# Decoder layer on one Trainium2 core: the gathered rows' numbers, the query bias and two key projections move behind the first batch's attention features

## The chip, the cores and the metric

The kernel runs on one core of one Trainium2 chip. The metric is the time of one execution in device microseconds (us); the median of several executions is given. Engines are named as in the profile: PE (TensorE, matmul) and PEld (its weight loads), DVE (VectorE), ACT (ScalarE), POOL (GpSimd), SP (SyncE, which issues most of the transfers).

## The reference

A decoder layer with three blocks, each followed by a residual sum and a layer norm, over x of 8 batches x 256 rows x 256 features:

```python
# A: linear attention with positive random features, 16 heads of 16, 64 features
phi(x) = exp(x@proj - max(x@proj)) * exp(-0.5*|x|^2) + EPS
num = phiQ @ (phiK^T V);  den = phiQ . sum(phiK);  x1 = ln(x + (num/den) @ Wo + bo)
# B: cross attention on ctx (8 x 77 x 256) with rotary angles on q and k
k = rope(ctx @ Wk^T + bk);  q = rope(x1 @ Wq^T + bq);  x2 = ln(x1 + softmax(q k^T) v @ Wo^T + bo)
# C: a gated feed-forward on every row, and a mixture of 8 experts on 512 gathered rows
x_moe = x2[index_b, index_t]
...
final_out = shared_out.at[index_b, index_t].set(shared_moe_out + expert_moe_out)
```

## The kernel before

**Stages.** A batch goes through stage A (linear attention), stage B (cross attention) and stage C (feed-forward). The stages are pipelined over the batches: `steps` calls `step(a, b, c)` with stage A of batch i, stage B of batch i-1 and stage C of batch i-2. The first step, `step(0, None, None)`, has stage A of batch 0 alone; the second, `step(1, 0, None)`, has A of batch 1 and B of batch 0. After the last batch a stage D gathers 512 rows of x2, runs the experts and scatters the results.

**Order of work.** Each engine has its own written-out list of instructions, in order, with waits on semaphores; there is no planner. Whatever stands ahead in an engine's list is finished ahead.

**Preparations.** Work that is done once stands among the first two steps, written on each engine as `pre_...` or `prep_...`:

- `prep_numbers` (L1410, DVE) turns the index tables into row numbers: 14 dependent instructions, each waiting for the one before by `index_link`. It waits for the two transfers of `index_loads` (L1335, L1336; the second one spreads 4 KB over 128 partitions, 512 KB in all).
- `prep_same` (L1434, DVE), `prep_rows` (L1368, POOL) and `prep_targets` (L1438, DVE) find rows that are named twice. `prep_same` reads `row_to`, which `prep_numbers` writes.
- `pre_queries` (L981, DVE) makes the rotated query bias `rbqT` in four instructions; it waits for `cst` (the tables) and `cols`. The result is read in the second step.
- `pre_keys(i)`, i = 0 to 3: PE multiplies a quarter of the context by two weights (L369, 8 matmuls of 308 columns, into the same two banks each time), DVE adds a bias and multiplies by the tables (L991, two instructions), POOL adds the two halves (L1155). The banks are shared, so PE's `pre_keys(i)` for i > 0 waits until `pre_dve` has reached 2 + 2i, that is until DVE has done `pre_keys(i-1)`. `pre_dve` counts two instructions of `pre_queries` and two of each `pre_keys`.

**Stage A in the first step.** PE projects keys and queries (`kq_proj`), then `features(0,0)`, `norms(0)`, `features(0,1)`, `values(0)`, `features(0,2)`, `features(0,3)`, then four pieces of `kv` (keys times values) and `features_T(0,0)`, the transposes of the query features. DVE handles each feature quarter by `f_maximum` (L911) and `f_subtract` (L917, L923), after a copy of the norms (L1041). `values` waits for `f_subtract(0,0)`, whose bank it takes. `features_T(0,0)` waits, in the first step, until `pre_dve` has reached 2 + 8 (L719), that is until DVE's `pre_keys(3)` is done; it writes the banks that the keys used. The second step's work on PE begins right behind it.

**DVE's list in the first step, before:** `prep_numbers`, a memset of `pr`'s pad, `pre_queries`, `f_maximum(0)`, norms copy, `f_subtract(0)`, `f_maximum(1)`, `f_subtract(1)`, `pre_keys(0)`, `f_maximum(2)`, `f_subtract(2)`, `f_maximum(3)`, `f_subtract(3)`, `pre_keys(1)`, `prep_same`, `pre_keys(2)`, `pre_keys(3)`, `prep_targets`, then `norm_a`, which waits for the second step's numerators.

Of the kernel before, what the change touches and what calls it, by code (L numbers as in the profile page):

```python
# [46 lines left out]
HALF = DC * 4 * LK  # L47
# [18 lines left out]
C_COSK = C_REV + NE  # L66
# [5 lines left out]
C_END = C_SINQ + TT * D  # L72
# [42 lines left out]
def decoder_layer(nc, g, out):  # L115
    ctx = ExitStack()
    with ctx:
# [26 lines left out]
        cst = sb("cst", [P, C_END])  # L144
# [144 lines left out]
        @block.sync  # L289
        def _(sp):  # L290
            def load_rows(b):
                sp.dma_start(xrow[:], g["x"][b].rearrange("(t p) d -> p t d", p=P)).then_inc(xrow_loaded, 16)

            def load_x(b):
                sp.dma_start(xT[:], g["xT"][b]).then_inc(xT_loaded, 16)

            def place_values(b):

                after(sp, av_mm, 4, b - 1, 4)
                for h, row, at, key, n in PIECES:  # L300
                    values = vx[key:key + n, b, :, h, :] if isinstance(b, int) else \
                        vx[key:key + n, bass.ds(b, 1), :, h, :].rearrange("k b c e -> k (b c) e")
                    sp.dma_start(vbd[row:row + n, :, at:at + DK], values).then_inc(vbd_in, 16)

            sp.dma_start(w["ak"], g["w_ak"]).then_inc(L["qkw"], 16)
            load_x(0)
            sp.dma_start(w["aq"], g["w_aq"]).then_inc(L["qkw"], 16)
            D_.index_loads(sp)
            sp.dma_start(w["av"], g["w_av"]).then_inc(L["va"], 16)
            load_rows(0)  # L310
            sp.dma_start(ctxT[:], g["ctxT"]).then_inc(L["ctx"], 16)
            sp.dma_start(w["xk"], g["w_xk"]).then_inc(L["kx"], 16)
            sp.dma_start(w["xkr"], g["w_xkr"]).then_inc(L["kx"], 16)
            sp.dma_start(w["ao"], g["w_ao"]).then_inc(L["oa"], 16)
            sp.dma_start(bo_a[:], g["bo_a"].to_broadcast([P, D])).then_inc(L["oa"], 16)
            sp.dma_start(w["xv"], g["w_xv"]).then_inc(L["vx"], 16)
            sp.dma_start(w["xq"], g["w_xq"]).then_inc(L["xq"], 16)
            sp.dma_start(w["xo"], g["w_xo"]).then_inc(L["xo"], 16)
            sp.dma_start(w["s12"], g["w_s12"]).then_inc(L["ffn"], 16)
            sp.dma_start(w3s[:], g["w3s"]).then_inc(L["ffn"], 16)  # L320
            D_.loads(sp)

            def step(a, b, c):
                more = a is not None and not (isinstance(a, int) and a == B - 1)
                if b is not None:
                    if isinstance(b, int) and b == 0:
                        sp.wait_ge(L["vbd"], 16)
                        sp.wait_ge(pre_act, 1)
                    if isinstance(b, int) and b == 1:
                        sp.wait_ge(pre_act, B // 2)  # L330
                    place_values(b)
                if more:
                    after(sp, v_mm, 1, a, 1)
                    load_x(a + 1)
                if c is not None:
                    after(sp, x2_s, TT, c, TT)
                    sp.dma_start(x2_dram.rearrange("(b t p) d -> b p t d", b=B, p=P)[c], x2[:]).then_inc(x2_stored, 16)
                if more:
                    after(sp, xb_done, 1, a, 1)
                    load_rows(a + 1)  # L340
                if c is not None:
                    after(sp, y3_sum, TT, c, TT)
                    sp.dma_start(y3_dram.rearrange("(b t p) d -> b p t d", b=B, p=P)[c], y3[:]).then_inc(y3_stored, 16)
                    after(sp, x3_s, TT, c, TT)
                    sp.dma_start(out[c].rearrange("(t p) d -> p t d", p=P), x3[:]).then_inc(out_stored, 16)

            step(0, None, None)
            step(1, 0, None)
            step(2, 1, 0)
            with sp.Fori(3, B - 1) as i:  # L350
                step(i, i - 1, i - 2)
            step(B - 1, B - 2, B - 3)
            step(None, B - 1, B - 2)
            step(None, None, B - 1)
            D_.more_loads(sp)
            sp.wait_ge(x2_stored, 16 * B)
            sp.wait_ge(out_stored, 16 * B)

        @block.tensor
        def _(pe):  # L360
# [8 lines left out]
            def pre_keys(i):  # L369

                n, c, hb = CT // 2, i // 2, i % 2
                if i == 0:
                    pe.wait_ge(L["ctx"], 16)
                    pe.wait_ge(L["kx"], 32)
                    pe.wait_ge(L["cols"], 32)
                    pe.wait_ge(n_out, 1)
                else:
                    pe.wait_ge(pre_dve, 2 + 2 * i)
                for r, name in enumerate(("xk", "xkr")):
                    last = project(pre_banks[r][:, 0:n], lambda d: w[name][:, d, c * P:(c + 1) * P],  # L380
                                   lambda d: ctxT[:, d, hb * n:(hb + 1) * n], DC)
                last.then_inc(pre_pe, 1)
# [126 lines left out]
            def step(a, b, c):  # L509
# [138 lines left out]
                if A:  # L648
                    after(pe, f_sub, 4, a, 1)
                    if first:  # L650
                        pe.wait_ge(L["va"], 16)
                    values(a)
                    if first:
                        pre_keys(0)
                    if Bb:
                        after(pe, x1T_out, 1, b, 1)
                    if Cc:
                        after(pe, obT_out, 1, c, 1)
                    elif second:
                        pe.wait_ge(pre_dve, 12)  # L660
                    features(a, 2)
                    after(pe, f_sub, 4, a, 2)
                    features(a, 3)
                    if first:
                        pre_keys(1)
                if Bb:
                    after(pe, rope_s, 1, b, 1)
# [92 lines left out]
        def _(act):  # L760
# [134 lines left out]
            act.dma_start(cst[:, 0:C_COSK], g["cst"][:, 0:C_COSK]).then_inc(L["cst"], 16)  # L895
            act.dma_start(cols[:], g["cols"]).then_inc(L["cols"], 16)
            act.dma_start(rows[:], g["rows"]).then_inc(L["cols"], 16)
            act.dma_start(vbd[:], g["vbd"]).then_inc(L["vbd"], 16)
            act.dma_start(cst[:, C_COSK:C_END], g["cst"][:, C_COSK:C_END]).then_inc(L["tables"], 16)
            act.wait_ge(L["cols"], 32)  # L900
            steps(act, step)
            D_.scalar(act)
# [2 lines left out]
        def _(dve):  # L905
# [75 lines left out]
            def pre_queries():  # L981
                dve.wait_ge(L["tables"], 16)
                dve.wait_ge(L["cols"], 32)
                for c in range(DC):
                    tsc(rq_tmp[:, c, :], cosT, cols[:, BQ + c:BQ + c + 1], None, ALU.mult).then_inc(pre_dve, 1)
                dve.wait_ge(pre_dve, 2)
                for c in range(DC):
                    stt(out=rbqT[:, c, :], in0=sinT, scalar=cols[:, BQR + c:BQR + c + 1], in1=rq_tmp[:, c, :],
                        op0=ALU.mult, op1=ALU.add)

            def pre_keys(i):  # L991
                c, hb = i // 2, i % 2
                n = B // 2
                dve.wait_ge(pre_pe, i + 1)
                if i >= 2:
                    dve.wait_ge(pre_pool, i - 1)
                for r, (bias, table) in enumerate(((BK, cosk), (BKR, sink))):
                    stt(out=ktt[:, hb, r, :].rearrange("p (b k) -> p b k", k=LK),
                        in0=pre_banks[r][:, 0:n * LK].rearrange("p (b k) -> p b k", k=LK),
                        scalar=cols[:, bias + c:bias + c + 1], in1=table.unsqueeze(1).to_broadcast([P, n, LK]),  # L1000
                        op0=ALU.add, op1=ALU.mult).then_inc(pre_dve, 1)

            def pre_bias():
                dve.wait_ge(pre_pe, 4 + 4 + 1)
                nc.vector.tensor_copy(bo_b[:], bias_bank[:, 0:D]).then_inc(pre_dve, 1)
                nc.vector.tensor_copy(c3_s[:], bias_bank[:, D:2 * D]).then_inc(pre_dve, 1)
# [5 lines left out]
            def step(a, b, c):  # L1012
# [33 lines left out]
                    f_subtract(a, 1)  # L1046
                if second:
                    pre_centered()
                if first:
                    pre_keys(0)  # L1050
                if Cc:
                    after(dve, wx_mm, 1, c, 1)
                    after(dve, x1b_s, 1, c, 1)
# [43 lines left out]
                if A:  # L1097
                    f_subtract(a, 3)
                if first:
                    pre_keys(1)  # L1100
                    D_.prep_same(dve)
                    pre_keys(2)
                    pre_keys(3)
                    D_.prep_targets(dve)
# [28 lines left out]
                    after(dve, out_stored, 16, c - 1, 16)  # L1133
                    normalize(c, y3, mv3, rs3, rs3_s, x3, x3_s)

            D_.prep_numbers(dve)
            nc.vector.memset(pr[:, :, HALF:], 0.0).then_inc(pads, 1)
            pre_queries()
            steps(dve, step)
            D_.vector(dve)  # L1140

# [651 lines left out]
```

## Time and profile before

| | us |
|---|---|
| median of 3 executions | 471.44 (471.28 to 472.08) |
| profiled execution, its own time | 472.24 |
| its span, first to last instruction | 470.5 |
| DVE's first instruction starts | 11.82 |
| PE idle ahead of `values(0)` | 8.72 |
| `features_T(0,0)` starts on PE | 45.00 |

The profiled execution is one of its own; its time is 0.80 us (0.17%) over the median, and 1.74 us of it lie outside the span. Times inside the profile count from the span's start. A row of the timeline merges equal instructions in a row: start, duration, engine, line, what it writes and reads, and in brackets how long its engine had been idle and what released it.

### The profile page before, as it was taken

How to read it: one execution, taken by the hardware profiler on the slowest of the kernel's cores; microseconds unless marked ns; L12 is line 12 of the kernel's file. 1: busy time of each engine (PE TensorE's matmuls, PEld its weight loads, DVE VectorE, ACT ScalarE, POOL GpSimd, SP SyncE). 2: the span in 40 equal slices, each digit the busy share in tenths (PEclk: the TensorE clock that was granted, in tenths of full speed). 3: DMA queues.
4: the chain of work that ended last, by engine and by line, in shares of the span. 5: the costliest groups of instructions: out<-in, count | busy, mean ns of one | idle time of the engine just before them, and what ended most of it. 6: DMA issues, size and time to landing. Idle time of an engine off the chain costs nothing.

```text
span 470.5 us, 8040 instructions
## 1 busy us (share of the span) xinstructions
PE 423.2 (90%) x2594; PEld 337.5 (72%) x2594; DVE 322.3 (68%) x704; ACT 171.3 (36%) x263; POOL 111.9 (24%) x169
## 2 busy tenths in 40 slices
PE   5397998999999999999999999999999955999980
PEld 4266866898798789879878987987885734465650
DVE  0977269748957985895797589579856533268783
ACT  2042314634552553455255345525632501122210
POOL 2005025002121211212121121212122115332225
PEclk9789999999999999999999999999999976799986
DMA  8910001000120102012010201201001002311000
GB/s 285 361 32 1 25 5 46 0 2 7 46 68 5 49 1 67 6 46 67 3 49 0 67 6 46 67 3 26 22 26 27 25 30 81 89 46 45 22 0 24
DMA packets 26592, 21.46 MB, mean 46 GB/s; under 512 B 13441, under 2 KB 22153, under 8 KB 26442
## 3 DMA queue, kind: packets, MB, share of 16 engines
q1 hardware_dynamic: 25272, 18.36, 13.2%
q0 software_dynamic: 576, 1.31, 1.1%
q10 hardware_dynamic: 722, 1.52, 0.9%
q8 instruction: 11, 0.18, 0.2%
q14 instruction: 11, 0.09, 0.1%
HBM read 13.99 MB, written 6.82 MB: 44 GB/s over the span
## 4 chain that ended last, share of the span: by engine, by line
PE 80%; DVE 8%; issue 5%; DMA 3%; POOL 1%; ACT 1%; SPq 0%; DVEq 0%; ACTq 0%; POOLq 0%
PE psum L362 58%; PE psum L1527 6%; PE psum L495 4%; PE psum L470 3%; PE psum L456 3%; PE psum L1553 2%; DMA idx_int<-in_idx_rows 2%; PE psum L672 1%; DVE fmax L911 1%; DVE pr L1680 1%; DVE shift L917 1%; DMA pr<-x_rows,src_row 1%; PE psum L1392 1%; POOL out L1499 1%; PE psum L1548 1%
## 5 line engine op out<-in xcount | busy, mean ns | idle before, releaser
L1148 POOL TENSOR_SCALAR rs<-mv 128x2 f32<-128x2 f32 x24 | 4.6, 192 | 174.3 <-issue 148.3
L781 ACT ACTIVATE phi<-phi 128x1024 f32<-128x1024 f32 x32 | 33.6, 1051 | 29.0 <-DVE phi L923 29.0
L362 PEld LDWEIGHTS psum<-vbd,prT 128*128 128x128 f32 x320 | 37.8, 191 | 5.8 <-issue 4.5
L362 PE MATMUL psum<-vbd,prT 128*128 128x68 f32 (+1 forms) x320 | 40.0, 277 | 0.1
L923 DVE TENSOR_TENSOR phi<-psum,shift 128x1024 f32<-128x1024 f32 x32 | 39.2, 1224 | 1.1
L911 DVE TENSOR_REDUCE fmax<-psum 128x16 f32<-128x1024 f32 x32 | 39.0, 1219 | 0.6 <-PE psum L362 0.3
L362 PE MATMUL psum<-xT,weights 128*128 128x256 f32 x128 | 33.2, 408 | 5.0 <-DMA xT<-in_xT 5.0
L362 PEld LDWEIGHTS psum<-va,phi 128*128 128x128 f32 x256 | 31.5, 191 | 4.4 <-issue 3.3
L362 PE MATMUL psum<-projbd,qk 64*128 64x256 f32 x256 | 34.4, 396 | 0.1
L362 PE MATMUL psum<-va,phi 128*128 128x96 f32 x256 | 33.9, 277 | 0.0
L1527 PE MATMUL psum<-sq,w 128*128 128x512 f32 x64 | 32.0, 646 | 0.7 <-ACT sq L1575 0.7
L762 ACT ACTIVATE prT<-psum 128x512 f32<-128x512 f32 x40 | 23.0, 598 | 25.9 <-PE psum L495 25.9
L362 PEld LDWEIGHTS psum<-xT,weights 128*128 128x128 f32 x128 | 25.7, 207 | 8.7 <-issue 4.9
L362 PE MATMUL psum<-kvbd,phiqT 128*128 128x96 f32 x256 | 29.7, 274 | 0.0
L362 PEld LDWEIGHTS psum<-kvbd,phiqT 128*128 128x128 f32 x256 | 29.2, 192 | 0.0
L362 PEld LDWEIGHTS psum<-projbd,qk 64*128 64x128 f32 x256 | 22.6, 186 | 9.0 <-issue 6.7
L932 DVE TENSOR_REDUCE smax<-psum 128x8 f32<-128x616 f32 x32 | 25.3, 791 | 4.5 <-PE psum L362 4.5
L937 DVE TENSOR_TENSOR pr<-psum,smax 128x616 f32<-128x616 f32 x32 | 25.5, 796 | 2.3 <-DVE smax L932 1.4
L790 ACT ACTIVATE pr<-pr 128x616 f32<-128x616 f32 x32 | 22.9, 715 | 8.3 <-DVE pr L937 8.3
L762 ACT ACTIVATE obT<-psum 128x512 f32<-128x512 f32 x8 | 4.8, 597 | 58.0 <-PE psum L470 58.0
L362 PE MATMUL psum<-ktbd,qT 64*128 64x308 f32 x128 | 25.0, 469 | 0.4 <-issue 0.4
L362 PE MATMUL psum<-weights,xT 128*128 128x256 f32 x64 | 16.9, 411 | 8.7 <-DVE phi L923 8.7
(186 smaller groups left out, 829.2 us busy)
## 6 DMA issues: line engine op xcount, KB each, us to landing
xT<-in_xT SPq DMA_DIRECT2D x8, 256.0 KB, 2.8
xrow<-in_x SPq DMA_DIRECT2D x8, 256.0 KB, 2.9
w<-in_w_units SPq DMA_DIRECT2D x8, 256.0 KB, 2.7
x_rows<-x SPq DMA_DIRECT2D x8, 256.0 KB, 2.7
y_rows<-y SPq DMA_DIRECT2D x8, 256.0 KB, 3.0
out<-x SPq DMA_DIRECT2D x8, 256.0 KB, 2.1
w_units<-in_w_units SPq DMA_DIRECT2D x1, 1024.0 KB
cst<-in_cst ACTq DMA_DIRECT2D x1, 845.0 KB, 7.8
```

The lines of the kernel that those rows point to most:

```text
L362: return nc.tensor.matmul(o, l, r, start=start, stop=stop)
L456: last = nc.tensor.transpose(ft_banks[:, p * P:(p + 1) * P], phi[:, 1, t, p * P:(p + 1) * P], ident)
L470: last = nc.tensor.transpose(dst[:, (t * DC + c) * P:(t * DC + c + 1) * P], src[:, t, c * P:(c + 1) * P], ident)
L495: last = nc.tensor.transpose(p_banks[g][:, j * P:(j + 1) * P], pr[:, n // KC, n % KC * P:(n % KC + 1) * P], ident)
L762: return nc.scalar.activation(o, i, ACT.Copy, scale=s)
L781: nc.scalar.activation(f, f, ACT.Exp).then_inc(f_exp, 1)
L790: nc.scalar.activation(pr[:, u, 0:HALF], pr[:, u, 0:HALF], ACT.Exp, scale=SCALE).then_inc(s_exp, 1)
L911: nc.vector.tensor_reduce(fmax[:, u, :], f_banks[u][:].rearrange("p (h m) -> p h m", m=M), AX_X, ALU.max).then_inc(f_max, 1)
L923: tt(phi[:, u // 2, u % 2, :].rearrange("p (h m) -> p h m", m=M), f_banks[u][:].rearrange("p (h m) -> p h m", m=M), shift[:, u, :].unsquee ...
L932: nc.vector.tensor_reduce(smax[:, u, :].rearrange("p (s j) -> p s j", s=2), banks(s_banks[u][:]), AX_X, ALU.max).then_inc(s_max, 1)
L937: tt(pr[:, u, 0:HALF].rearrange("p (s j k) -> p s j k", s=2, k=LK), banks(s_banks[u][:]), smax[:, u, :].rearrange("p (s j) -> p s j", s=2) ...
L1527: last = mm(H_[k][:, r * NM:(r + 1) * NM], self.w12[k][:, r, c, :], self.xgT[:, c, :], start=c == 0, stop=c == DC - 1)
```

## The change

In the first step, on DVE, `prep_numbers` with the memset and `pre_queries` leave the head of the list; `pre_keys(0)` leaves its place behind `f_subtract(1)`. All three stand behind `f_subtract(3)` now, in the order `pre_queries`, `pre_keys(0)`, `pre_keys(1)`, `prep_numbers` and memset, and then as before `prep_same`, `pre_keys(2)`, `pre_keys(3)`, `prep_targets`. On PE, `pre_keys(0)` moves from behind `values(0)` to behind `features(0,3)`, right ahead of `pre_keys(1)`. On SP, the two index transfers move from behind the queries' weights to behind the weights `w_xv`, past eight other transfers. On ACT's queue, the second part of the tables goes ahead of `vbd`.

```diff
@@ sync
             load_x(0)
             sp.dma_start(w["aq"], g["w_aq"]).then_inc(L["qkw"], 16)
-            D_.index_loads(sp)
             sp.dma_start(w["av"], g["w_av"]).then_inc(L["va"], 16)
 ...
             sp.dma_start(w["xv"], g["w_xv"]).then_inc(L["vx"], 16)
+            D_.index_loads(sp)
             sp.dma_start(w["xq"], g["w_xq"]).then_inc(L["xq"], 16)
@@ tensor, step
                     values(a)
-                    if first:
-                        pre_keys(0)
 ...
                     features(a, 3)
                     if first:
+                        pre_keys(0)
                         pre_keys(1)
@@ scalar
+            act.dma_start(cst[:, C_COSK:C_END], g["cst"][:, C_COSK:C_END]).then_inc(L["tables"], 16)
             act.dma_start(vbd[:], g["vbd"]).then_inc(L["vbd"], 16)
-            act.dma_start(cst[:, C_COSK:C_END], g["cst"][:, C_COSK:C_END]).then_inc(L["tables"], 16)
@@ vector
+            def pre_numbers():
+
+                D_.prep_numbers(dve)
+                nc.vector.memset(pr[:, :, HALF:], 0.0).then_inc(pads, 1)
+
 ...
-                if first:
-                    pre_keys(0)
 ...
                     f_subtract(a, 3)
                 if first:
+                    pre_queries()
+                    pre_keys(0)
                     pre_keys(1)
+                    pre_numbers()
                     D_.prep_same(dve)
                     pre_keys(2)
                     pre_keys(3)
 ...
-            D_.prep_numbers(dve)
-            nc.vector.memset(pr[:, :, HALF:], 0.0).then_inc(pads, 1)
-            pre_queries()
             steps(dve, step)
```

## Rows read from the trace of the kernel before

**Rows 1.** The page, shares of the chain that ended last.

```profile
PE 80%; DVE 8%; issue 5%; DMA 3%; POOL 1%; ACT 1%; SPq 0%; DVEq 0%; ACTq 0%; POOLq 0%
```

**Rows 2.** The same chain in order of time: start us, us, what; first 110 us.

```profile
2.92 8.88 DMA idx_int<-in_idx_rows
...
21.80 1.14 DVE fmax L911
...
45.00 1.09 PE psum L456 x8
```

**Rows 3.** Timeline of DVE, 11 to 51 us.

```profile
11.82 0.70 DVE L1414 CAST pr<-idx_int 128x1032 f32<-128x1032 int32 x1 [11.82 <-DMA idx_int<-in_idx_rows]
...
19.98 0.17 DVE L1429 CAST src_row<-pr 128x4 uint32<-128x4 f32 x1
...
20.29 0.60 DVE L985 TENSOR_SCALAR rq_tmp<-cst,cols 128x256 f32<-128x256 f32 x2
...
22.86 0.21 DVE L1041 COPY halfn<-psum 128x64 f32<-128x64 f32 x1
...
23.39 1.23 DVE L923 TENSOR_TENSOR phi<-psum,shift 128x1024 f32<-128x1024 f32 x1
...
25.99 1.23 DVE L923 TENSOR_TENSOR phi<-psum,shift 128x1024 f32<-128x1024 f32 x1
...
31.48 1.23 DVE L911 TENSOR_REDUCE fmax<-psum 128x16 f32<-128x1024 f32 x1
...
35.55 1.22 DVE L923 TENSOR_TENSOR phi<-psum,shift 128x1024 f32<-128x1024 f32 x1
...
37.59 0.48 DVE L1435 TENSOR_SCALAR qc<-row_to 128x512 f32<-128x512 f32 x1
...
40.46 0.97 DVE L998 SCALAR_TENSOR_TENSOR ktt<-psum,cols,cst 128x308 f32<-128x308 f32 x2
```

**Rows 4.** Timeline of the first 100 us, PE's matmuls.

```profile
12.88 2.00 PE L362 MATMUL psum<-cst,sq 128*128 128x96 f32 x16 [0.20 <-ACT qk L762]
...
14.80 1.14 PE L362 MATMUL psum<-projbd,qk 64*128 64x256 f32 x8
...
24.66 3.63 PE L362 MATMUL psum<-weights,xT 128*128 128x256 f32 x8 [8.72 <-DVE phi L923]
...
32.23 2.34 PE L362 MATMUL psum<-weights 128*128 128x308 f32 x8
...
34.41 1.92 PE L362 MATMUL psum<-va,phi 128*128 128x96 f32 x16
...
74.00 1.89 PE L362 MATMUL psum<-weights,xT 128*128 128x256 f32 x8
```

**Rows 5.** Stretches of the first step: length, engines' busy time, PEclk, DMA share, GB/s.

```profile
15.94:17.80 1.86, 0.00 (x0) 0.00 (x0) 1.76 (x4) 0.00 (x0) 0.00 (x0) 0.99 1.03 332
17.80:24.66 6.86, 0.00 (x0) 0.00 (x0) 6.46 (x15) 0.01 (x1) 0.00 (x0) 0.50 0.93 309
24.66:28.10 3.44, 3.44 (x8) 2.82 (x9) 2.48 (x3) 2.10 (x2) 0.00 (x0) 0.51 0.00 1
28.10:36.20 8.10, 8.10 (x49) 6.18 (x48) 5.57 (x8) 3.66 (x4) 0.85 (x1) 1.00 0.17 34
36.20:45.00 8.80, 6.33 (x34) 4.75 (x33) 6.27 (x12) 1.62 (x3) 4.63 (x6) 1.00 0.00 1
```

**Rows 6.** Timeline of PE behind the last batch, from 380 us.

```profile
386.99 1.11 PE L470 MATMUL psum<-cst,x 128*128 128x128 f32 x4 [3.85 <-DVE x L979]
```

**Rows 7.** Short stretches there, PE alone: length, busy, PEclk, DMA share, GB/s.

```profile
386.00:386.50 0.50, 0.00 (x0) 0.92 0.00 0
...
393.00:393.50 0.50, 0.00 (x0) 0.76 0.19 49
```

**Rows 8.** Timeline of SP's queue: issue of the last weights that `pre_keys(0)` needs.

```profile
5.88 0.67 SPq L313 DMA_DIRECT2D weights<-in_w_xkr  x1
```

**Rows 9.** DMA issues of the first 25 us: KB, us from issue to landing.

```profile
weights<-in_w_xkr SPq DMA_DIRECT2D x1, 256.0 KB, 10.2
```

## The prediction, made before the result was known

> **What bounds the kernel now.** I read the page's chain first: PE makes four fifths of it, DVE 8% [rows 1]. Batches overlap, so a shift of the second step's start reaches the end unless something later was waiting for an event that doesn't shift; the question is only when the second step starts. The chain in order of time says what sets that: the index table's transfer until 11.80 us, DVE's list from 11.82 on, and at 45.00 PE's `features_T(0,0)`, from where it is nearly all PE [rows 2]. The reader is to see that DVE, with PE waiting for it, sets the first 45 us. Then the timelines of DVE and PE [rows 3, 4] give each piece's length, and the clock of the stretches [rows 5 to 7] says what a pause of PE costs. The mark on which I do the whole sum is the start of `features_T(0,0)`: it waits until DVE's `pre_keys(3)` is done.
>
> **Why the first 8 us are really won.** Before, DVE spends 11.82 to 20.15 on the numbers, 0.14 on the memset, 20.29 to 21.80 on the query bias, and only then takes the first maximum, though PE's norms were done at 14.88 [rows 2, 3, 4]. Now DVE's first job is `f_maximum(0)`, which needs PE's features of about 12.7 and is done before the norms. Then:
> - Norms done 14.88. From the effective start of their copy (22.94, when the reduction of 1.14 us from 21.80 ends) to the end of the first subtraction (23.39 + 1.23 = 24.62) it was 1.68. With 0.07 for the wait: 16.63. Before 24.62, so 8.0 earlier.
> - Second quarter, 24.62 to 27.22 before, 2.60: done 19.23.
> - PE: `features(0,1)` ended at 15.94, so its pause ahead of `values` shrinks from 8.72 to 0.7. Before, the clock was at half (0.50, 1.2 GHz) from 17.80, and the eight value matmuls took 3.63; the same eight take 1.89 at full clock [rows 4, 5]. I take 1.89: values 16.67 to 18.56, `features(0,2)` 1.14 more, so DVE has the third quarter at about 19.65, a wait of 0.4.
> - Third and fourth quarters ran without a gap, 31.48 to 36.77, 5.29 [rows 3]: done 24.95. Before it was 36.77: 11.8 us earlier.
>
> **What it costs behind that.** DVE's list from there, with what PE has to do between:
> - `pre_queries` 1.51: 26.46. Its tables have landed long before.
> - `pre_keys(0)`: PE did its part at 20.8 to 23.1 (its last weights, issued at 5.88, landed 10.2 later at 16.1 even in the old order [rows 8, 9]). DVE's part 0.97: 27.43.
> - PE's `pre_keys(1)` may start only now, since `pre_keys(0)` used both banks: 2.34 at full clock [rows 4], then DVE 0.97: 30.8. Before, PE's part was hidden under the DVE work of the third quarter; the merging of the two key pieces uncovers it. Price: 2.3 us in which DVE idles.
> - The numbers and the memset, 8.33 + 0.14 with the gaps between: 39.3.
> - `prep_same`, 37.59 to 40.46, 2.87: 42.2.
> - `pre_keys(2)` on DVE 0.97: 43.1. PE has computed it at about 34 to 36 and finished `kv` near 37 (1.92 for two pieces [rows 4]); there is nothing more for it. Queued behind on PE is `pre_keys(3)`, which waits for exactly this, and behind it the whole second step.
> - PE's `pre_keys(3)` 2.34, DVE's 0.98, 0.06 of waits: `features_T(0,0)` at 46.6.
> So at full clock the mark lies 1.6 us later than 45.00. The instructions ahead of it are the same; DVE starts 0.9 later than before (12.7 against 11.82) and then waits 1.0 for the norms, 0.4 for the third quarter and 2.4 for each of two key pieces. The numbers have left a place where they held up everything for one where they hold up the last two key pieces, and with them PE.
>
> **The clock.** PE now has two pauses on this path instead of one: about 23.1 to 27.5 (4.3 us) ahead of `pre_keys(1)`, and about 37 to 43 (over 6 us) ahead of `pre_keys(3)`. Before, the granted clock was down 1.9 us after PE's last matmul in the pause of 8.72 and came back 3.4 us after it resumed [rows 5]; behind the last batch, a pause of 3.85 lowered it too, within its last 0.5 us before 386.5, and it stayed low until 393.2, 6.2 after the restart [rows 6, 7]. Shorter pauses between 36.20 and 45.00, 2.5 us in all, left it at 1.00 [rows 5]. So both new pauses should lower it. The eight key matmuls at half clock: 3.63 x 308/256 = 4.37, against 2.34, is 2.03 more each. Bounds for each: 0 (clock kept) to 2.03 (low to the end); with a return 3.4 us after the restart it is 1.6. I take 1.8 each, 3.6 in all. What is still at half clock behind `pre_keys(3)` (transposes and projections of the second step, on the path) is 0 to 1.5; by then 5.4 us have gone since the restart, between the two cases of 3.4 and 6.2, so I take 0.2.
>
> On this the Trainium skill ("TensorE: Matmul & The Clock Gate", HAM oscillation) says that waits for data, cut between short bursts of matmuls, put PE back to half clock burst after burst; by it both key pieces run low and the mark comes at about 50.4, without it at 46.6. The drop in the 8.72 pause agrees; the sum above stands on the rows alone.
>
> The sum for the mark is 46.6 + 3.6 + 0.2 = 50.4, that is 5.4 later than before. Ends: 46.6 (+1.6) and 46.6 + 4.06 + 1.5 = 52.2 (+7.2).
>
> **The other parts.** The two index transfers go past eight others; issued near 7.5 us, even with 12 us of landing they are there by 20, and are needed at 31: nothing. The transfers they leave behind come 1 to 1.5 us sooner; the only start that waits for one is the first projection (4.97), which was issued ahead of them: 0 to -0.3, I take 0. `vbd` behind the tables is needed first in the second step: nothing. POOL's `ktr` additions and the bias add `xb` come later with the mark and have over 10 us of cover. POOL's `ktr` of key piece 1 now meets the first instructions of the numbers rather than `prep_same` (where instructions after the first, of 0.48, took up to 1.06): the meeting changes place, 0 to +0.5 either way, I take 0.
>
> The Trainium skill ("TensorE: Matmul & The Clock Gate", Architectural detail) has VectorE as strictly in order, with no passing in its queue. By it the numbers hold up the two key pieces, as in my sum; could the keys pass, the mark would come near 40, as in the first rival. That rule speaks against this change; the rows only show instructions in their written order.
>
> **Result.** The profiled execution's own time of 472.24 gives 477.6; less its 0.80 over the median, 471.44 + 5.4 = 476.8.
>
> **Rivals.**
> 1. Faster: the numbers are hidden. If DVE reached `pre_keys(2)` no later than PE ends `kv`, some 37 us, PE would go straight on: `pre_keys(3)` 2.3 and 1.0 on DVE, mark at 40 to 41, time about 467. Place: DVE between key pieces 1 and 2. For it: the features are 11.8 us earlier. Against: numbers and `prep_same` are 11.3 us, PE has 6.2 us of other work there (two key pieces and `kv`). It decides if the former fell under the latter. 5%.
> 2. No change to be seen: later steps take it up, because something in the second step was waiting for an unshifted event, such as a load. Against: the chain from 45.00 on is PE work released by DVE or ACT. Needs nearly all of the 1.6 at kept clock. About 471.5. 5%.
> 3. Slower, clock kept in both pauses: +1.6, 473.0. For it: the short pauses after 36.20 kept it. 8%.
> 4. Slower, the clock low for one key piece only: +3.4 to +3.8, 475.0. For it: the first new pause is only 4.3 us. 20%.
> 5. My forecast, both low: 475.9 to 478.6. 62%.
>
> **Numbers.** The likeliest case gives 476.8, its own range 475.9 to 478.6. To hold 8 in 10 I add case 4 and, as the lower bound of the unknown clock, case 3: 473.0 to 478.6. Within 0.2% (0.9 us, about what a measurement here can tell) 5%; faster 5%; slower 90%.
>
> **What would show it.** In the profile after: the first maximum on DVE at about 12.7; the eight value matmuls at some 1.9 us instead of 3.63; the fourth subtraction ended near 25; DVE idle 2.3 to 4.4 us ahead of its `pre_keys(1)`; the numbers' first cast at 31 to 33; PE idle over 5 us ahead of `pre_keys(3)` with the granted clock at 0.5; `features_T(0,0)` near 50. From there on both traces should run in parallel to the end. I am wrong if that mark comes before 45, if the clock stays up, or if the distance from the mark to the end changes by more than 1 us.

## The result and the profile after

| | before | after |
|---|---|---|
| median, us | 471.44 (470.69 to 472.88, 5 runs) | 475.08 (474.76 to 475.28, 5 runs) |
| ratio | | 1.0071, 95% interval 1.0052 to 1.0090 |
| profiled execution, own time / span | 472.24 / 470.5 | 474.86 / 473.1 |
| `features_T(0,0)` starts (the mark) | 45.00 | 50.46 |
| from the mark to the last instruction | 425.5 | 422.6 |

The change makes the kernel slower by 0.7%, 3.6 us at the medians; the interval of the ratio lies clear of 1. The mark moved by 5.46 us, but in this pair of profiles 2.9 us came back behind it, after the last batch's attention.

DVE's timeline of the changed kernel answers to [rows 3]. The features came early as forecast, the numbers stand in their new place, and DVE waits 4.57 us for PE in two places:

```profile
12.73 1.23 DVE L910 TENSOR_REDUCE fmax<-psum 128x16 f32<-128x1024 f32 x1 [12.73 <-PE psum L362]
...
15.23 1.22 DVE L922 TENSOR_TENSOR phi<-psum,shift 128x1024 f32<-128x1024 f32 x1
...
23.68 1.22 DVE L922 TENSOR_TENSOR phi<-psum,shift 128x1024 f32<-128x1024 f32 x1
...
26.26 0.98 DVE L997 SCALAR_TENSOR_TENSOR ktt<-psum,cols,cst 128x308 f32<-128x308 f32 x2
...
31.80 0.98 DVE L997 SCALAR_TENSOR_TENSOR ktt<-psum,cols,cst 128x308 f32<-128x308 f32 x2 [4.57 <-PE psum L362]
32.71 0.69 DVE L1416 CAST pr<-idx_int 128x1032 f32<-128x1032 int32 x1
...
41.63 0.14 DVE L1005 MEMSET pr<- 128x96 f32 x1
...
43.88 0.97 DVE L997 SCALAR_TENSOR_TENSOR ktt<-psum,cols,cst 128x308 f32<-128x308 f32 x2
...
49.42 0.98 DVE L997 SCALAR_TENSOR_TENSOR ktt<-psum,cols,cst 128x308 f32<-128x308 f32 x2 [4.57 <-PE psum L362]
```

PE's timeline of the changed kernel answers to [rows 4]: the value matmuls run at full clock, and the two key pieces behind the pauses take 4.47 us instead of 2.3:

```profile
16.51 1.99 PE L362 MATMUL psum<-weights,xT 128*128 128x256 f32 x8 [0.79 <-DVE phi L922]
...
20.36 2.34 PE L362 MATMUL psum<-weights 128*128 128x308 f32 x8
...
27.29 4.47 PE L362 MATMUL psum<-weights 128*128 128x308 f32 x8 [4.59 <-DVE ktt L997]
...
33.82 2.27 PE L362 MATMUL psum<-weights 128*128 128x308 f32 x8
...
44.91 4.47 PE L362 MATMUL psum<-weights 128*128 128x308 f32 x8 [7.06 <-DVE ktt L997]
...
50.46 1.09 PE L456 MATMUL psum<-cst,phi 128*128 128x128 f32 x8 [1.08 <-DVE ktt L997]
```

Stretches of the changed kernel, with the columns of [rows 5], show the clock at half in both key pieces (0.50 in the first, 0.53 in the stretch of the second) and full again in the second step:

```profile
15.94:23.00 7.06, 6.19 (x32) 4.34 (x32) 6.36 (x8) 5.34 (x6) 0.00 (x0) 1.00 1.07 373
23.00:27.00 4.00, 0.00 (x0) 0.00 (x0) 3.90 (x9) 0.40 (x1) 0.00 (x0) 0.85 0.34 99
27.00:31.00 4.00, 3.71 (x7) 2.52 (x8) 0.24 (x1) 0.00 (x0) 0.83 (x1) 0.50 0.02 4
31.00:36.00 5.00, 5.00 (x27) 4.22 (x26) 4.06 (x7) 0.00 (x0) 1.22 (x1) 0.84 0.00 0
36.00:44.00 8.00, 1.84 (x17) 1.68 (x15) 7.61 (x16) 1.62 (x3) 1.86 (x3) 0.71 0.00 1
44.00:50.00 6.00, 4.47 (x8) 2.52 (x8) 1.43 (x4) 0.00 (x0) 1.79 (x3) 0.53 0.00 0
50.00:60.00 10.00, 9.54 (x68) 8.54 (x69) 5.17 (x13) 3.56 (x5) 2.72 (x4) 1.00 0.11 28
```

From the mark on, the two traces run in parallel: DVE's `oaT` copies start 5.46 us later for batch 0 (65.08 against 59.62) and 5.43 later for batch 7 (348.97 against 343.54). They part only in the tail, behind the last batch's attention. The timeline of the kernel before, at the last product with `w_xo`:

```profile
378.82 0.60 ACT L762 ACTIVATE obT<-psum 128x512 f32<-128x512 f32 x1 [4.20 <-PE psum L470]
...
379.46 3.68 PE L362 MATMUL psum<-weights,obT 128*128 128x256 f32 x8 [0.75 <-ACT obT L762]
...
400.83 6.70 PE L1527 MATMUL psum<-sq,w 128*128 128x512 f32 x8 [0.69 <-ACT sq L1575]
```

and of the changed kernel:

```profile
384.25 0.60 ACT L761 ACTIVATE obT<-psum 128x512 f32<-128x512 f32 x1 [4.20 <-PE psum L470]
...
384.90 1.99 PE L362 MATMUL psum<-weights,obT 128*128 128x256 f32 x8 [0.75 <-ACT obT L761]
...
404.66 5.38 PE L1529 MATMUL psum<-sq,w 128*128 128x512 f32 x8 [0.69 <-ACT sq L1577]
```

The product with `w_xo` has the same wait and the same matmuls, but runs at half clock before and at full clock after: 1.69 of the 2.9 us. Most of the rest is the first product on the gathered rows (L1527, in the changed kernel L1529), 6.70 against 5.38 us. Both begin at half clock (the mean over the product is 0.55 before and 0.68 after); the clock comes back sooner in the second.

### The profile page after: what moved, and what is told of

Its sections match the earlier page's. It is cut to its first block, busy times and chain, and to the rows that moved or that the text cites. A ratio compares the mean times of both kernels' runs of the same rounds, so it can differ in the third digit from the quotient of the medians.

```text
span 473.1 us, 8040 instructions
## 1 busy us (share of the span) xinstructions
PE 421.6 (89%) x2594; PEld 336.1 (71%) x2594; DVE 321.9 (68%) x704; ACT 171.3 (36%) x263; POOL 112.3 (24%) x169
## 4 chain that ended last, share of the span: by engine, by line
PE 81%; DVE 9%; issue 5%; DMA 2%; POOL 1%; ACT 1%; SPq 0%; DVEq 0%; ACTq 0%; POOLq 0%
PE psum L362 59%; PE psum L1529 6%; PE psum L495 4%; PE psum L470 3%; PE psum L456 3%; PE psum L1555 2%; PE psum L671 1%; DVE pr L1682 1%; DVE shift L916 1%; DMA xT<-in_xT 1%; DMA pr<-x_rows,src_row 1%; DVE ktt L997 1%; DVE fmax L910 1%; PE psum L1394 1%; POOL out L1501 1%
## 5 line engine op out<-in xcount | busy, mean ns | idle before, releaser
L362 PE MATMUL psum<-xT,weights 128*128 128x256 f32 x128 | 31.9, 396 | 5.3 <-DMA xT<-in_xT 5.3
L362 PE MATMUL psum<-weights 128*128 128x308 f32 (+1 forms) x64 | 21.0, 483 | 11.7 <-DVE ktt L997 11.7
L1529 PE MATMUL psum<-sq,w 128*128 128x512 f32 x64 | 30.6, 623 | 0.7 <-ACT sq L1577 0.7
L799 ACT ACTIVATE phiqT<-psum 128x1024 f32<-128x1024 f32 x16 | 16.3, 1021 | 29.4 <-PE psum L456 29.4
```

Of the source, the lines that this page charges most:

```text
L362: return nc.tensor.matmul(o, l, r, start=start, stop=stop)
L799: nc.scalar.activation(phiqT[:, t].rearrange("p q t -> p (q t)"), ft_banks[:], ACT.Copy, bias=EPS_PHI).then_inc(ft_out, 1)
L1529: last = mm(H_[k][:, r * NM:(r + 1) * NM], self.w12[k][:, r, c, :], self.xgT[:, c, :], start=c == 0, stop=c == DC - 1)
```

## The experiments

Besides the medians, each run is read by three numbers of its profile: the mark; the distance from the mark to the last batch's `obT` copy on ACT; and from there to the end (the tail; the spans it is taken from are given to 0.1 us). Ratios are to the kernel before, measured beside it on the same chip.

| run | median us | ratio (95%) | mark | mark to obT | tail |
|---|---|---|---|---|---|
| before, as shown | 471.44 | | 45.00 | 333.82 | 91.68 |
| `before_again` | 471.15 | 0.9997 (0.9984 to 1.0009) | 46.46 | 333.80 | 89.84 |
| after, as shown | 475.08 | 1.0071 (1.0052 to 1.0090) | 50.46 | 333.79 | 88.85 |
| `after_again` | 474.47 | 1.0089 (1.0055 to 1.0123) | 49.12 | 333.80 | 89.78 |
| `e1_loads` | 477.27 | 1.0129 (1.0099 to 1.0158) | 51.22 | 333.81 | 89.87 |
| `e2_lists` | 474.16 | 1.0083 (1.0056 to 1.0109) | 50.00 | 333.81 | 88.49 |
| `e3_numbers_first` | 476.52 | 1.0114 (1.0063 to 1.0166) | 51.12 | 333.80 | 90.18 |
| `e4_keys0_back` | 470.04 | 0.9969 (0.9954 to 0.9985) | 45.06 | 333.79 | 88.25 |
| `e5_numbers_late` | 465.57 | 0.9886 (0.9869 to 0.9902) | 39.66 | 333.82 | 89.92 |
| `e6_both` | 459.90 | 0.9752 (0.9722 to 0.9782) | 35.21 | 333.81 | 89.98 |
| `e7_filled` | 477.60 | 1.0135 (1.0116 to 1.0153) | 52.35 | 333.79 | 89.86 |
| `e8_filled_to_fit` | 471.41 | 1.0016 (1.0001 to 1.0031) | 45.91 | 333.82 | 89.97 |

The middle distance is the same within 0.03 us in all twelve. So the mark and the tail are all there is to explain.

**Only the transfers' order.** The kernel before with `index_loads` behind `w_xv` (shown) and the tables ahead of `vbd`:

```diff
-            D_.index_loads(sp)
 ...
             sp.dma_start(w["xv"], g["w_xv"]).then_inc(L["vx"], 16)
+            D_.index_loads(sp)
```

> The kernel before with only the order of the transfers changed (index tables behind w_xv, tables ahead of vbd); every engine's list stays. In the changed kernel the index rows landed at 18.2 us instead of 11.8. Theory (the order of the transfers only follows the new lists and has no worth of its own): here the numbers at DVE's head wait for them, so DVE starts 6.4 us later and features_T(0,0) comes 6 to 7 us later than 45.0, at 51 to 52; time 475 to 478. Rival (the sooner weights speed the front up): the mark at or before 45 and the time within 0.5 us of before or under it.

The numbers' cast started at 17.57 instead of 11.82, 5.75 us later, and the mark came at 51.22; the time was 477.27. The sooner weights gave the front nothing. The transfers' order fits the new lists and has no worth of its own.

**Only the lists.** The changed kernel with the old order of transfers (that of SP is shown; ACT's is the old one too):

```diff
             sp.dma_start(w["aq"], g["w_aq"]).then_inc(L["qkw"], 16)
+            D_.index_loads(sp)
 ...
-            D_.index_loads(sp)
             sp.dma_start(w["xq"], g["w_xq"]).then_inc(L["xq"], 16)
```

> The changed kernel with the old order of transfers; only the lists of DVE and PE are changed. Theory (all of the change's time comes from the lists): mark at 50.2 to 50.7 like the changed kernel's 50.46, time 474.5 to 477 by where the clock's falls meet the last batch. Rival (the transfers help by 1 to 2 us): mark at 51.5 or later.

Mark 50.00 (forecast 50.2 to 50.7), between the 49.12 and 50.46 of the changed kernel's two profiles; the median of 474.16 is a little under the forecast's 474.5. So the change's time comes from the lists.

**Numbers back at the head.** The index transfers are back in their old place too. Only the query bias and key piece 0 stay behind the features:

```diff
-                    pre_numbers()
                     D_.prep_same(dve)
 ...
+            pre_numbers()
             steps(dve, step)
```

> The changed kernel with the numbers and their transfers back at the head; only the query bias and key piece 0 stay behind the features. Theory (two parts of the change are each harmful): features end near 33 to 34, key piece 1 is uncovered behind a pause, mark at 49 to 51, so the move of key piece 0 alone costs 4 to 6 us at the mark; time 474 to 477. Rival (the numbers' place is all that costs): mark within 1 us of 45.

Mark 51.12, 0.1 past the theory's range, time 476.52; the features ended at 34.99, 1 us later than forecast. About 1 us of the mark is that the index rows landed only at 12.96, against 11.82 and 12.01 in the two profiles of the kernel before. The mark is 4.7 to 6.1 us later than theirs, so putting key piece 0 right ahead of piece 1, with the query bias, costs 3.7 to 5.0 us there even with the numbers where they were. PE's piece 1 came behind a pause, with DVE idle for 4.57 us:

```profile
37.38 4.48 PE L362 MATMUL psum<-weights 128*128 128x308 f32 x8 [4.60 <-DVE ktt L997]
```

**Key piece 0 back in its place.** The opposite half:

```diff
@@ tensor
                     values(a)
+                    if first:
+                        pre_keys(0)
 ...
                     if first:
-                        pre_keys(0)
                         pre_keys(1)
@@ vector, behind f_subtract(a, 1)
+                if first:
+                    pre_queries()
+                    pre_keys(0)
 ...
                 if first:
-                    pre_queries()
-                    pre_keys(0)
                     pre_keys(1)
```

> The changed kernel with one part undone: pre_keys(0) back behind values (PE) and behind the second subtraction (DVE), the query bias just ahead of it; the numbers stay between key pieces 1 and 2. Theory (the uncovered key piece costs its PE time, at half clock 4.5 us): the wait of 4.57 us on DVE ahead of pre_keys(1) is gone, the fourth subtraction ends near 27, the mark comes at 45.5 to 46.5, with PE's pause ahead of pre_keys(3) still at half clock. Time 4.0 to 5.0 us under the changed kernel's if the end is alike, 470 to 472.5. Rival (only the numbers' place counts): the mark stays above 49 and the time at 474 to 476.

Mark 45.06, 0.4 ahead of the range, with DVE's wait at key piece 1 gone; time 470.04. This is the changed kernel without the merged pieces, and it is 0.15 to 0.46% faster than before. So what the change costs at the mark is the merging: 50.46 and 49.12 with it, 45.06 without, and 45.00 and 46.46 in the kernel before. The numbers' new place is not clearly better or worse than the old one. What DVE wins at the head it gives back in PE's pause ahead of key piece 3, 7.96 us in this run's timeline, with the piece itself at 4.19:

```profile
22.24 2.34 PE L362 MATMUL psum<-weights 128*128 128x308 f32 x8
...
27.72 2.34 PE L362 MATMUL psum<-weights 128*128 128x308 f32 x8 [1.39 <-DVE ktt L998]
...
39.79 4.19 PE L362 MATMUL psum<-weights 128*128 128x308 f32 x8 [7.96 <-DVE ktt L998]
```

**PE kept busy in the pauses.** The changed kernel with matmuls into a bank nobody reads then; they add work and leave the result alone:

```diff
                 else:
+                    if i != 2:
+                        pe.wait_ge(f_sub, 3)
+                        for _ in range({1: 16, 3: 28}[i]):
+                            mm(bank(3)[:, 0:D], ident, qk[:, 0, 0, :])
                     pe.wait_ge(pre_dve, 2 + 2 * i)
```

> The changed kernel with PE kept busy in its two new pauses: 16 matmuls of 256 columns ahead of key piece 1, 28 ahead of key piece 3, into a bank that nobody reads; nothing of the output changes. Theory (3.9 us of the mark's 5.46 are the half clock that the two pauses bring): both key pieces take 2.3 instead of 4.47 us, the granted clock stays at 1.00, and the mark comes at 46.2 to 47.0; time 470 to 472 when the end is alike. Rival (the clock is a side show, the order of the lists costs it all): mark stays at 50 or later, or the fillers themselves delay the key pieces by over 1 us.

This run didn't decide. Each call is two matmul instructions in the trace, so the fillers took 7.07 and 12.28 us, longer than the pauses, and held the key pieces back: mark 52.35. The key pieces themselves took 2.24 at a granted clock of 1.00. Once more, with 9 and 15 calls:

> The filled kernel once more with fillers that fit: 9 and 15 calls instead of 16 and 28, since each call showed up as two matmul instructions of 0.22 us and the fillers took 7.07 and 12.28 us, longer than the pauses of 4.59 and 7.06. Now 4.0 and 6.6 us. Theory (3.9 us of the mark's 5.46 are half clock): granted clock 1.00 through both pauses, key pieces at 2.24, mark at 46.0 to 46.8, time 470.0 to 472. Rival (the clock costs little): mark at 49 or later, time 474 or more.

PE's timeline of that run:

```profile
22.26 4.05 PE L362 MATMUL psum<-qk,cst 128*128 128x256 f32 x18
27.01 2.34 PE L362 MATMUL psum<-weights 128*128 128x308 f32 x8 [0.71 <-DVE ktt L1001]
...
34.81 6.67 PE L362 MATMUL psum<-qk,cst 128*128 128x256 f32 x30
42.49 2.34 PE L362 MATMUL psum<-weights 128*128 128x308 f32 x8 [1.01 <-DVE ktt L1001]
45.91 1.09 PE L460 MATMUL psum<-cst,phi 128*128 128x128 f32 x8 [1.08 <-DVE ktt L1001]
```

The granted clock stays at 1.00, the pieces are back at 2.34 and the mark is at 45.91, a little under the forecast and 3.2 to 4.6 us ahead of the changed kernel's two. The time is 471.41. Measured beside it, the changed kernel took 474.47 and the kernel before 470.56. So the half clock behind the two pauses makes up nearly four fifths of what the change costs in time (3.1 of 3.9 us). This is not a cost next to that of the merging: the first of the two pauses is there because of it. The Trainium skill ("TensorE: Matmul & The Clock Gate", HAM oscillation) describes waits for transfers, cut between short bursts of matmuls, that put PE back to half clock each time. Here the waits are for DVE, and the trace agrees, with 4.47 against 2.34 us for the same eight instructions.

**The numbers behind the keys.** The changed kernel, but DVE does all key pieces first, and uses its idle time in the second step:

```diff
@@ vector, step
                     pre_keys(1)
-                    pre_numbers()
-                    D_.prep_same(dve)
                     pre_keys(2)
                     pre_keys(3)
-                    D_.prep_targets(dve)
+                    pre_numbers()
 ...
                     norm_a(a, 1)
+                if first:
+                    D_.prep_same(dve)
@@ vector, behind the oaT copy
+                if second:
+                    D_.prep_targets(dve)
@@ gpsimd, from behind pre_keys(1) to behind xb
+                if first:
+                    D_.prep_rows(pool)
```

> The changed kernel with the numbers moved behind key piece 3 on DVE (then norm_a, prep_same; prep_targets behind the first oaT copy, POOL's prep_rows behind xb); key piece 0 stays where the change put it. Theory: only the pause ahead of key piece 1 is left (its piece at half clock), mark at 41 to 42.5, time 465 to 468. Rival (numbers hold up the second step): time 470 or more.

Mark 39.66, ahead of the theory's 41 to 42.5, time 465.57: 1.1% faster than before. Key piece 1 took 3.88, as the clock came back inside it.

**Both.** Key piece 0 back in its place and the numbers behind the keys:

> As the run with key piece 0 back, and the numbers moved again: DVE does key pieces 1, 2 and 3 first, then the numbers, norm_a, prep_same; prep_targets goes behind the first oaT copy and POOL's prep_rows behind xb. Theory (my first rival's mechanism: what gates the second step is key piece 3, and DVE has some 12 us of idle time in the second step's first 18): mark at 35.5 to 38, second step delayed by at most 2 us by the numbers, time 461 to 465. Rival (the numbers then hold up norm_a and oaT as much as is won): the distance from the mark to the oaT copy grows from 14.6 by over 6 us and the time is 468 or more.

Mark 35.21 and 459.90 us, 2.5% faster than before (2.2 to 2.8%), better than both kernels; mark and time both came slightly ahead of what was forecast. In its timeline the key pieces come without a long pause, the numbers run beside the second step's first matmuls, and the `oaT` copy waits for nothing but PE:

```profile
26.91 0.97 DVE L998 SCALAR_TENSOR_TENSOR ktt<-psum,cols,cst 128x308 f32<-128x308 f32 x2
27.93 2.34 PE L362 MATMUL psum<-weights 128*128 128x308 f32 x8 [1.39 <-DVE ktt L998]
...
31.87 2.27 PE L362 MATMUL psum<-weights 128*128 128x308 f32 x8
...
35.08 0.69 DVE L1421 CAST pr<-idx_int 128x1032 f32<-128x1032 int32 x1
35.21 0.86 PEld L456 LDWEIGHTS psum<-cst,phi 128*128 128x128 f32 x8 [1.57 <-DVE ktt L998]
...
45.26 0.14 DVE L1006 MEMSET pr<- 128x96 f32 x1
...
49.84 0.69 DVE L1024 COPY oaT<-psum 128x512 f32<-128x512 f32 x1 [0.55 <-PE psum L470]
```

`norm_a`, held up by the numbers, starts 10.1 us after the mark instead of 5.5, but the `oaT` copy still starts 14.63 after it, where it was 14.62: DVE's slack took up the difference.

**Both kernels once more**, for what differs between executions of one kernel.

> The kernel before once more, with a profile. Theory (what the changed kernel's end won back, 2.9 us from the mark to the last instruction, is where the clock's falls happen to meet the work behind the last batch, and differs between executions of one kernel): the distance from features_T(0,0) to the end, 425.5 in the profile shown, comes out between 421 and 427 and the tile of 8 matmuls by w_xo for the last batch takes either 1.99 or up to 3.7 us. Rival (the shorter end belongs to the change): again within 0.5 us of 425.5 with the same slow matmuls.

> The changed kernel once more, with a profile. Theory (the clock's falls in the two pauses come in every execution, those behind the last batch vary in what they meet): both exposed key pieces again at 4.2 to 4.5 us, mark at 49.8 to 50.6; from the last batch's obT copy to the end anywhere from 88.2 to 90.5 us instead of 88.85. Rival (the falls in the pauses vary too): one of the two pieces at 2.3 to 3.5 us.

The distance from the mark to the end came out at 423.6 for the kernel before, within the theory's range, with the last `w_xo` product fast. Its timeline:

```profile
380.91 1.99 PE L362 MATMUL psum<-weights,obT 128*128 128x256 f32 x8 [0.75 <-ACT obT L762]
```

The mark moved too, to 46.46: the clock came back near 30.8 instead of 28.0 and was still low for most of key piece 0, which took 3.42 us instead of 2.24:

```profile
28.42 3.42 PE L362 MATMUL psum<-weights 128*128 128x308 f32 x8
```

The changed kernel's mark was 49.12, below my 49.8 to 50.6: both pieces began at half clock and took 3.86 and 3.89, not the expected 4.2 to 4.5, since the clock came back inside them:

```profile
27.15 3.86 PE L362 MATMUL psum<-weights 128*128 128x308 f32 x8 [4.59 <-DVE ktt L997]
...
44.15 3.89 PE L362 MATMUL psum<-weights 128*128 128x308 f32 x8 [7.53 <-DVE ktt L997]
```

So the falls in the two pauses came in both profiles of the changed kernel and in that of `e2_lists`, and how much of a piece they cover varies.

## Why the prediction was right, and where it wasn't

**Right: the direction and how it comes about.** These steps came as forecast: the features' lead (fourth subtraction ended at 24.90, forecast 24.95), the end of the bias at 26.3 (26.46), key piece 1 uncovered, the numbers' cast at 32.71 (31 to 33), the idle PE ahead of key piece 3 (7.06 us, forecast over 5), the clock at half in both pauses, and the mark at 50.46 (50.4). The lists alone gave a mark of 50.00, and the transfers' order won nothing.

**At full clock** the forecast mark was 46.6. The mark shown, 50.46, less twice the 2.13 us of half clock is 46.20, so this part of the sum was 0.4 too much. The run with the fitting fillers had 45.91; its first maximum came 0.28 us sooner (12.45 against 12.73). The numbers and `prep_same` took 11.17 us together (32.71 to 43.88), where I had counted 11.3. The numbers took more (8.92 us from the first cast to the memset, where it was 8.42) and `prep_same` less (2.20 for 2.87), since POOL's addition now meets the former. With the clock kept by the fillers, DVE waited 2.43 us for PE at each key piece, as forecast (2.4). One reading in the first rival was too long: with the clock kept PE has 4.7 us of other work behind DVE's key piece 1 (30.29 to 34.97 in that run), not 6.2.

**Mis-sized: the clock's price.** I took 1.8 us for each pause. In the profile shown it was 2.13 (4.47 less 2.34), past my upper bound of 2.03; in the second profile it was about 1.5. The bound came from the 3.63 us of the value matmuls before, but there the clock was back at about 28.0, ahead of their end at 28.29. In `before_again`, at half clock throughout, the same eight took 3.78. That the sum still met the first profile's mark is partly luck: 0.7 too little here stood against 0.4 too much in the full-clock part and the 0.2 behind it that wasn't there.

**Wrong: the step from the mark to the time.** I added 5.4 to the median as if both the mark of 45.00 and the 425.5 behind it were the kernel's own. I wrote that I would be wrong if that distance changed by more than 1 us; it changed by 2.9. The kernel before has marks of 45.00 and 46.46 and tails of 91.68 and 89.84 in two executions, and 91.68 is the longest of twelve. Between the means of the two profiles each, the mark moved by 4.1 (45.73 to 49.79) and the distance behind it by -1.5 (424.57 to 423.11), 2.6 in all. The medians say 3.6, with an interval of 2.5 to 4.2, and 3.9 in the second measurement. So the likeliest time of 476.8 was 1.7 too high, and even my likeliest case's own range, 475.9 to 478.6, missed 475.08. The whole range, 473.0 to 478.6, holds it only because rivals 3 and 4 had widened it. The 475.0 of rival 4 is nearest by number, but that is chance: its mechanism, the clock low for one key piece only, came in no profile of the changed kernel.

**The rivals.** "The numbers are hidden" was worked out as 467; by itself it wasn't what happened, but its place was right: moving the numbers behind the keys gave 465.57. "Clock kept" was made to happen by the fillers, and gave 471.4, 0.9 over the kernel before beside it, where I had put 473.0 (1.6 over). What I didn't see is how much of it each part makes. Undoing the merging alone takes 5.4 us off the mark (50.46 to 45.06), all that the change had put on it. Moving the numbers behind the keys takes off 10.8 (50.46 to 39.66), but that place is better than either kernel's; between the old place and the new one the numbers make no clear difference at the mark.

**The tail.** The twelve profiles show tails of 88.25 to 91.68 us. Two products in them vary with the clock: that with `w_xo` (1.99 to 3.68 us, slow in `before`, `e1_loads` and `e5_numbers_late`) and the first on the gathered rows (5.13 to 6.75). Less these two, all twelve tails lie between 81.1 and 81.6. That the clock is what differs is read from the traces; no run held it fixed there. What stays open is how often these falls hit in the executions without a profile, and why they hit one execution and not the next.

## What to carry to other kernels

Moving a piece of work behind another wins nothing while it is still ahead of what the waiting engine needs next: look for the last gate (here `pre_keys(3)`) and put it behind that, where the engine has slack. Of pieces that hand a bank back and forth between two engines, keep other work between them; put back to back, each shows its whole round trip. Count a new pause of PE at its length and at what the next matmuls cost at half clock, and don't take one profile's distance to the end as constant when the clock falls in it.

## What the runs showed of the hardware

- The same eight key matmuls took 2.24 to 2.34 us at a granted clock of 1.00 and 4.47 to 4.48 at 0.50; values between, such as 3.42, 3.86 and 4.19, were pieces in which the clock came back. In the first 55 us a pause of 4.6 us lowered it in each of the five profiles that had one, and the pauses of 1.4 us ahead of a key piece lowered it in no profile.
- The length of the pause alone does not decide. Behind the last batch of the kernel before, the granted clock went to 0.50 at 379.6, at the start of the product with `w_xo`, though PE had only paused for 0.81 and 0.75 us just before. With the same two pauses it stayed at 1.00 in `before_again` and in the changed kernel.
- DVE and POOL slow each other where they meet. In the changed kernel the first `TENSOR_SCALAR` of the numbers took 0.95 us beside POOL's `ktr`, where its later twins take 0.43; that `ktr` took 1.22 where the one before took 0.83. In the run with both moves a `TENSOR_SCALAR` took 1.53 beside `xb`. The Trainium skill ("SBUF — State Buffer", SBUF: two separate sides) has a port pair that the two share under an exclusive lock, held for a whole instruction while the other waits. The trace agrees, as DVE's instruction ends at 34.38, just behind POOL's at 34.09:

```profile
32.87 1.22 POOL L1160 TENSOR_TENSOR ktr<-ktt 128x308 f32<-128x308 f32 x1 [4.71 <-DVE ktt L997]
33.43 0.95 DVE L1420 TENSOR_SCALAR pr<-pr 128x516 f32<-128x516 f32 x1
...
35.14 0.43 DVE L1422 TENSOR_SCALAR pr<-pr 128x516 f32<-128x516 f32 x1
```
